# Causal row maxima of short score pieces taken for several heads at once from one PSUM bank

### Which function is being tuned?

```python
scores = jnp.einsum('bhqd,bhkd->bhqk', q, k) / jnp.sqrt(jnp.float32(HEAD_DIM))
causal = jnp.where(jnp.tril(jnp.ones((S, S), jnp.float32)) == 0, -1000000000.0, 0.0)
scores = scores + causal
attn = jax.nn.softmax(scores, axis=-1)          # subtracts the maximum of each row
out = jnp.einsum('bhqk,bhkd->bhqd', attn, v)
...
x = x + 0.5 * _L0_ffn_ref(_layernorm(x, axis=-1), ...)
x = x + _L0_attn_ref(_layernorm(x, axis=-1), ...)
x = x + 0.5 * _L0_ffn_ref(_layernorm(x, axis=-1), ...)
```

### Which lines change?

Pieces of 128 keys are now made for four heads, and pieces of 256 keys for two heads, side by side in one bank: 48 pieces per group become 38 units. Each head has its own score product; one mask product serves all heads of the unit, with the 128-column mask repeated; one reduction writes all of the unit's columns of `MX`. The order is now by query tile first, then by head. The share of each step follows from the new count.

```diff
-MAXP = [(h, q, c, min(C, P * (q + 1) - C * c)) for tiles in (range(4), range(4, TPB))
-        for h in range(GH) for q in tiles for c in range(q // 4 + 1)]
+def max_units(tiles):
+    found = []
+    for q in tiles:
+        for c in range(q // 4 + 1):
+            cols = min(C, P * (q + 1) - C * c)
+            n = min(GH, C // cols)
+            found += [(tuple(range(h, h + n)), q, c, cols) for h in range(0, GH, n)]
+    return found
+
+
+MAX_EARLY = len(max_units(range(4)))
+MAXP = max_units(range(4)) + max_units(range(4, TPB))
 MAX_N = len(MAXP)
-MAX_EARLY = 4 * GH
...
-            o = MAXB[n % 3]
+            o = MAXB[n % 3][:, 0:len(heads) * cols].rearrange("p (h n) -> p h n", n=cols)
             diag = q // 4 == c
-            ins = nc.tensor.matmul(o[:, 0:cols], STQ[g % 2][0:STACK, h, q * P:q * P + P], STK[g % 2][0:STACK, h, c * C:c * C + cols],
-                                   start=True, stop=not diag)
+            for k, h in enumerate(heads):
+                ins = nc.tensor.matmul(o[:, k, :], STQ[g % 2][0:STACK, h, q * P:q * P + P], STK[g % 2][0:STACK, h, c * C:c * C + cols],
+                                       start=(k == 0), stop=not diag and k == len(heads) - 1, skip_group_check=True)
             if diag:
-                ins = nc.tensor.matmul(o[:, cols - P:cols], ID16[:, :], MASK16[:, :], start=False, stop=True)
+                mask = MASK16[:, :].unsqueeze(1).to_broadcast([P, len(heads), P])
+                ins = nc.tensor.matmul(o[:, :, cols - P:cols], ID16[:, :], mask, start=False, stop=True, skip_group_check=True)
             ins.then_inc(at["mx_ps"], 1)
...
-            nc.vector.tensor_reduce(MX[:, c, h * TPB + q:h * TPB + q + 1], MAXB[n % 3][:, 0:cols], AX.X, ALU.max).then_inc(at["mx_red"], 1)
+            o = MAXB[n % 3][:, 0:len(heads) * cols].rearrange("p (h n) -> p h n", n=cols)
+            rows = MX[:, c, 0:GH * TPB].rearrange("p (h q) -> p h q", h=GH)[:, heads[0]:heads[-1] + 1, q]
+            nc.vector.tensor_reduce(rows, o, AX.X, ALU.max).then_inc(at["mx_red"], 1)
```

More of the change, by code:

```diff
@@ L876, in max_pe @@
         def max_pe(pe, b, g, n):
-            h, q, c, cols = MAXP[n]
+            heads, q, c, cols = MAXP[n]
             i = (4 * b + g) * MAX_N + n
```

### What does the profiler show before the change?

The page is one execution under the profiler, slowest core; times in us unless marked ns, Lnnn a source line. Parts: engine busy times, 40 slices in busy tenths (PEclk is TensorE's granted clock), DMA queues, the critical chain, the costliest instruction groups (busy, mean ns, idle before and its releaser), DMA issues.

```text
span 1823.7 us, 32206 instructions
## 1 busy us (share of the span) xinstructions
PE 1512.1 (83%) x10208; PEld 1088.7 (60%) x10208; DVE 1134.5 (62%) x2759; ACT 776.7 (43%) x1634; POOL 653.5 (36%) x621
## 2 busy tenths in 40 slices
PE   2347999999955789889997999989963999999991
PEld 2336888888954235435543544444433988888881
DVE  5553445554536888879986888778533455554555
ACT  1112444444412156655574556556642444444430
POOL 1463445555533204401341135030033354445541
PEclk9999999999986599999998999999985999999996
DMA  9923222222021321222122312121013222222226
GB/s 316 286 93 130 90 89 91 92 91 91 23 93 60 104 83 45 90 65 63 54 80 59 84 53 87 56 83 53 3 46 111 75 92 90 91 89 92 92 78 228
DMA packets 127904, 168.25 MB, mean 92 GB/s; under 512 B 15557, under 2 KB 112399, under 8 KB 126720
## 3 DMA queue, kind: packets, MB, share of 16 engines
q1 hardware_dynamic: 111344, 130.52, 23.0%
q0 software_dynamic: 12288, 32.14, 5.2%
q10 hardware_dynamic: 4160, 4.19, 0.6%
HBM read 100.70 MB, written 67.60 MB: 92 GB/s over the span
## 4 chain that ended last, share of the span: by engine, by line
PE 44%; DVE 11%; issue 4%; DMA 3%; ACT 2%; SPq 2%; POOL 1%; POOLq 0%; DVEq 0%; ACTq 0%
PE bank L488 9%; PE bank L475 9%; PE bank L971 6%; PE bank L884 6%; PE bank L943 5%; DVE MX L896 4%; PE bank L703 4%; SPq L812 2%; DMA GF<-token_out 1%; DVE BST L261 1%; PE bank L946 1%; PE bank L287 1%; ACT PR L956 1%; PE bank L887 1%; DVE XN L273 1%
## 5 line engine op out<-in xcount | busy, mean ns | idle before, releaser
L956 ACT ACTIVATE PR<-bank 128x512 f32<-128x512 f32 (+3 forms) x768 | 351.7, 491 | 236.1 <-PE bank L946 183.3
L896 DVE TENSOR_REDUCE MX<-bank 128x1 f32<-128x512 f32 (+3 forms) x768 | 384.5, 551 | 99.0 <-PE bank L887 54.2
L556 DVE CAST HH<-GE 128x512 fp32r<-128x512 f32 x256 | 139.0, 543 | 350.1 <-ACT GE L519 349.3
L488 PE MATMUL bank<-W2H,HH 128*128 128x256 f32 x1024 | 287.6, 281 | 11.2 <-DVE HL L558 11.2
L884 PE MATMUL bank<-STK,STQ 96*128 96x512 bf16 (+3 forms) x768 | 260.1, 349 | 43.7 <-DVE MX L896 28.9
L519 ACT ACTIVATE GE<-bank 128x512 f32<-128x512 f32 x256 | 151.9, 598 | 325.8 <-PE bank L475 311.1
L488 PE MATMUL bank<-W2H,HL 128*128 128x256 f32 x1024 | 285.4, 279 | 0.0
L488 PE MATMUL bank<-W2L,HH 128*128 128x256 f32 x1024 | 285.3, 279 | 0.0
L943 PE MATMUL bank<-STQ,STK 99*128 99x512 bf16 (+3 forms) x768 | 255.2, 337 | 16.2 <-ACT PR L956 10.2
L633 POOL DMA_INDIRECT token_out<-YS,GOAL x128 | 130.3, 1018 | 345.9 <-ACT YS L533 313.4
L884 PEld LDWEIGHTS bank<-STK,STQ 96*128 96x128 bf16 x768 | 76.9, 100 | 223.0 <-DVE MX L896 161.8
(11 more groups left out here) (140 smaller groups left out, 2348.0 us busy)
## 6 DMA issues: line engine op xcount, KB each, us to landing
WRAW<-in_L_ffn_w_dram SPq DMA_DIRECT2D x32, 1024.0 KB, 8.4
XR<-expert_rows SPq DMA_DIRECT2D x32, 514.0 KB, 4.2
qk_parts<-PT SPq DMA_DIRECT2D x32, 384.0 KB, 2.7
STQ<-qk_parts SPq DMA_DIRECT2D x192, 64.0 KB, 2.2
STK<-qk_parts SPq DMA_DIRECT2D x192, 64.0 KB, 2.2
expert_rows<-G SPq DMA_DIRECT2D x16, 514.0 KB, 10.3
token_out<-G SPq DMA_DIRECT2D x8, 1024.0 KB, 20.2
G<-token_out SPq DMA_DIRECT2D x8, 1024.0 KB, 5.5
```

The costliest lines, as they stand in the source:

```text
L488: ins = nc.tensor.matmul(o, h[:, f % 4, rows], w[:, f, :], start=(f == 0 and t % 2 == 0 and i == 0), stop=(f == NF - 1 and i == 2), skip_g ...
L556: nc.vector.tensor_copy(HH[:, f % 4, :], GE[:, f % 2, :]).then_inc(s["h_hi"], 1)
L896: nc.vector.tensor_reduce(MX[:, c, h * TPB + q:h * TPB + q + 1], MAXB[n % 3][:, 0:cols], AX.X, ALU.max).then_inc(at["mx_red"], 1)
L956: nc.scalar.activation(PR[:, n % (2 * GH), 0:cols], STB[n % 2][:, 0:cols], ACT.Exp, scale=SCORE_SCALE).then_inc(at["exp"], 1)
```

### How fast was the old version?

| what | value |
|---|---|
| median of 3 runs | 1830.02 us (1822.68, 1830.02, 1830.41) |
| profiled execution: span | 1823.7 us (no separate time of its own is listed) |
| attention with maxima, about | 600 to 1300 us of the span |
| TensorE matmul busy, whole span | 1512.1 us (83%) |
| VectorE busy, whole span | 1134.5 us (62%) |
| reductions to row maxima (line 896) | 768, 384.5 us |

### What did the forecast say?

TensorE was taken as busiest, VectorE close behind, so the gain lay in TensorE's waits for VectorE. About 2 us from the opening reductions and some 11 us from waits for the maxima sum to 13 us: 1817 us, range 1802 to 1829.

### Faster or slower?

Change in run time: -1.6%.

The changed kernel takes 1798.4 us (median of 4 runs, 1795.41 to 1800.21), against 1827.8 us for the kernel before in the same comparison. The ratio is 0.9841 with a 95% interval of 0.9824 to 0.9859: faster by 1.6%, some 29 us, and outside the range of the forecast on the fast side. In the lines of after, L894 is the score product for the maxima (L884 before), L898 the mask product (L887), L909 the reduction (L896), L929 the transpose (L916), L956 and L969 the scores and their exponentials (L943 and L956).

A forecast was written before the change was run, and what follows sets the result against it.

The forecast's parts named there:

- TensorE's work hardly changes, so the gain must come where TensorE waits for VectorE: In attention: TensorE keeps its score products and mask columns, losing only 160 instructions; gain comes from its waits for VectorE.
- 24 us of VectorE time go, and a third of the waits with them: Packed reductions save VectorE 14 us plus 10 us; a third of TensorE's waits for the maxima, some 11 us, goes.
- The forecast sum of 13 us for VectorE: Whole forecast gain: about 2 us from the opening reductions plus some 11 us from TensorE's waits for the maxima.
- TensorE's waits for the maxima fall by some 11 us: Waits of 23.6 us before the max products and 10.8 us before the transpose: a third goes, some 11 us.
- The opening run gives back about 2 us: First 34 reductions, 17.2 us, where VectorE alone sets the pace: packed pieces and wider units give back about 2 us.
- A packed unit holds up VectorE and the scores behind it, 1840 us: Rival: late VectorE starts and held scores cost 0.1 us per 96 packed units, 1840 us; chance of over 0.5% slower 0.07.

### Why was the prediction right in direction and too small?

**The main cause is room in the banks, which the forecast did not count.** TensorE writes score pieces into three PSUM banks in turn and VectorE empties them, between other work of its own. Before, each short piece took a whole bank, so TensorE could be three pieces ahead at most, however narrow they were. A packed unit holds four or two pieces in one bank, so the same three banks hold more work and VectorE may be late without stopping TensorE. Three runs show it. With the new order and places alone, each piece still in its own bank, the kernel was 10 us slower than before (ratio 1.0055). With the pieces of a unit in one bank besides, but all reductions and mask products still short and single, it was 16 us faster than before (ratio 0.9912): 26 us from sharing banks. TensorE's wait for a free bank fell with it from 31.6 to 12.9 us. And the changed kernel with two banks in place of three took 1849.8 us against 1798.4. What these runs do not separate is the shared bank from its single handover, since a unit with one bank is also handed over once: whether shared banks with a handover for every single piece would do as well wasn't tried.

The Trainium skill, in "Perfetto Trace Analysis", section "Optimization Strategy", says that the same gap repeating on the engine that should be saturated can mean too little PSUM for the next tile. This case's traces agree: in the kernel with order and places alone, where four pieces followed each other and three banks were there, the fourth waited 2.50 us, one of 49 such waits of 31.6 us in all, and that wait is absent in the same step where the four share a bank.

**"TensorE's work hardly changes, so the gain must come where TensorE waits for VectorE."** This is the step that failed. It holds for the columns: four pieces of 128 columns with their masks kept TensorE for 0.45 us packed, and for 0.46 us with single mask products. But TensorE's busy time from the first to the last exponential fell from 639.3 to 629.8 us, nearly 10 us that the forecast put at nothing; idle time in the same stretch fell by 10.8 us, about what it forecast. The missing time is not that of the instructions saved. With 160 mask products more than the changed kernel the busy time was 629.1 us; with the changed kernel's own instructions and two banks in place of three it was 644.8 us. So it follows the room in the banks. How it divides between the granted clock (0.96 and 0.97 on average) and products that overlap better when none waits was not measured.

**"24 us of VectorE time go, and a third of the waits with them."** This gave the gain the wrong cause. The price per instruction was right, since a reduction of 512 columns into four outputs took 689 ns, into one 682. But by the page of the profile the reductions fell by 19 us only (384.5 to 365.6), and such time is worth about a third of itself: with 24 us taken off the wide reductions of the kernel before, and nothing else, it got 8 to 9 us faster. The forecast sum of 13 us for VectorE is, by chance, close to what packed reductions and packed mask products gave together.

**The ledger.** In parts of 1828 us: order and places +10 (ratio 1.0055), shared banks −26 (to 0.9912), packed reductions and mask products together −13 (to 0.9841), sum −29. The split of the 13 us is not sharp: with the reductions alone taken apart again the kernel lost 4 us by the ratios, with the mask products alone 8, and the intervals are about 4 us wide to either side.

**"TensorE's waits for the maxima fall by some 11 us."** They did, from 34.4 to 24.0 us in the stretch after 640 us, but that is luck, for the reason was another: they fell as far with the short reductions back, as long as banks were shared (12.9 and 11.6 us, 24.5 in all). And part of the relief came back elsewhere: the wait for ScalarE's exponentials rose from 5.6 to 11.2 us. Nor is the idle time always the whole price of a full set of banks. After the 2.50 us wait named above, TensorE ran the next 3 us at a granted clock of 0.50, the lower of its two levels of 1.2 and 2.4 GHz, where the changed kernel ran the same part of the step at 1.00.

**"The opening run gives back about 2 us."** Right in size: from the first reduction to the first exponential it took 31.5 us instead of 34.2. But with the short reductions and mask products back in the shared banks it took 31.5 us as well (602.6 to 634.1 us), so packed reductions are not shown to be the reason.

**"A packed unit holds up VectorE and the scores behind it, 1840 us."** This did not happen. VectorE's idle time ahead of the reductions of short pieces fell from 41 us to 17 us (3.2 and 13.5); ahead of those of 384 columns it rose from 3.9 to 18.4 us, and for all reductions it fell from 99.0 to 71.3 us. What was slow was the opposite: the pieces of a unit behind each other without a shared bank, at 1839.7 us.

**What the forecast did not see at all: the places.** Each step has a slot for pieces beside each of its four heads. In steps with two or three units, the new count puts the first in the slot of the second head, behind one more score product, where the stacked keys (loaded by a DMA) have mostly landed; TensorE's wait for them fell from 10.2 to 2.6 us. With all units of these steps put back one slot in the changed kernel, the time was 1810.9 us, 12 us more. A like move made in the kernel before, of one piece in two steps of a group, gave nothing (ratio 1.0016): the wait for the keys fell to 4.3 us and the wait for a free bank rose from 23.6 to 32.6 us. That the places pay only together with shared banks fits both runs, but the two moves are not the same, so it is not shown.

### What carries over to other kernels?

When two engines pass tiles through a few banks, count how many pieces one stretch of the program puts in against the number of banks: packing short pieces into one bank buys run-ahead, and that can be worth more than the instructions it saves. A wait on the ring is to be priced by what fills it, not by the busy time of the engine behind it. Take a wait away only after looking at the next one: here later places for the first pieces were worth 12 us in the kernel with shared banks, and a like move in the kernel before only traded one wait for another. And do not put an engine's own time at nothing because its work stays: TensorE's busy time moved by nearly 10 us with the same columns.

### What did the runs show of the hardware?

Busy time and granted clock (the column ahead of the last two) in two stretches of the kernel with order and places alone, ahead of and behind its 2.50 us wait:

```profile
1185.00:1191.00 6.00, 4.77 (x37) 1.98 (x39) 4.85 (x18) 3.57 (x8) 0.00 (x0) 1.00 0.36 106
...
1194.50:1197.50 3.00, 2.98 (x22) 1.79 (x22) 1.40 (x5) 1.20 (x4) 2.39 (x3) 0.50 0.25 88
```

and the same step in the changed kernel, which does not wait there:

```profile
1163.00:1166.00 3.00, 3.00 (x34) 1.40 (x27) 2.47 (x15) 1.41 (x5) 0.00 (x0) 1.00 0.04 11
```

Here a single wait of 2.5 us, in which TensorE was idle, was followed by products at half the clock, and TensorE was busy for 2.98 of 3.00 us. It is not so each time: in the same kernel another step's wait of 2.31 us was followed by 3 us at the full clock.

```profile
894.85 0.23 PE L899 MATMUL bank<-STK,STQ 96*128 96x128 bf16 x1 [2.31 <-DVE MX L911]
```

```profile
894.90:897.90 3.00, 3.00 (x34) 2.52 (x34) 1.89 (x7) 2.13 (x6) 2.92 (x4) 1.00 0.00 0
```

The other point is the flat price of a reduction out of one bank, 682 to 689 ns for one, two or four outputs of 512 columns in all.
